# Attention scores from 32 rows of one copy of the queries, two units of two groups issued together

**Trace summary.** One profiled execution on the slowest core, in us unless ns is written; L12 is line 12 of the kernel. 1 busy time (PEld: TensorE's weight loads), 2 busy tenths in 40 slices (PEclk: granted clock), 3 DMA queues, 4 the chain that ended last, 5 costly groups with the idle time before them and its releaser, 6 DMA issues.

```text
span 7749.6 us, 147710 instructions
## 1 busy us (share of the span) xinstructions
PE 6952.8 (90%) x53876; PEld 3829.8 (49%) x53876; DVE 4854.1 (63%) x9455; ACT 3714.7 (48%) x6721; POOL 414.4 (5%) x164
## 2 busy tenths in 40 slices
PE   7998899998899998999988998889998899988897
PEld 4445555455454554544555544545455454544552
DVE  4666666656666666666666666666666666666665
ACT  4554444544445544455444454444554445544442
POOL 0000000000000000000000000000000000000000
PEclk9999999999999999999999999999999999999998
DMA  1000000000000000000000000000000000000000
GB/s 44 8 12 12 12 6 8 12 12 12 10 3 12 12 12 12 6 8 12 12 12 6 7 12 12 12 11 2 12 12 12 12 6 8 12 12 12 4 8 11
DMA packets 68401, 82.76 MB, mean 11 GB/s; under 512 B 13504, under 2 KB 66752, under 8 KB 67008
## 3 DMA queue, kind: packets, MB, share of 16 engines
q1 hardware_dynamic: 67520, 71.38, 3.5%
HBM read 19.94 MB, written 12.85 MB: 4 GB/s over the span
## 4 chain that ended last, share of the span: by engine, by line
PE 74%; DVE 13%; issue 6%; ACT 4%; SPq 1%; DMA 1%; DVEq 0%; ACTq 0%
PE lbank L587 40%; PE wbank L587 27%; PE wbank L697 5%; DVE lrs L1177 1%; DVE mx L1135 1%; SPq L563 1%; DMA xsb<-lxparts 1%; DVE qf L1234 1%; ACT qs L935 1%; PE wbank L725 1%; ACT lrs L972 1%; DVE qf L1224 1%; PE wbank L617 1%; ACT rs L928 0%; DVE vbd L1125 0%
## 5 line engine op out<-in xcount | busy, mean ns | idle before, releaser
L945 ACT ACTIVATE pts<-wbank 98x452 f32<-98x452 f32 x1024 | 556.7, 544 | 992.4 <-PE wbank L697 992.1
L587 PE MATMUL wbank<-kbd,qs 128*49 128x196 f32 x8192 | 931.8, 344 | 47.7 <-DVE pr L1137 47.7
L977 ACT ACTIVATE ex<-lbank,cst 112x512 f32<-112x512 f32 x896 | 586.6, 684 | 603.5 <-PE lbank L587 599.7
L1210 DVE SCALAR_TENSOR_TENSOR kf<-ex,lbank 112x512 f32<-112x512 f32 x896 | 592.0, 685 | 414.7 <-ACT ex L977 407.6
L1234 DVE TENSOR_TENSOR qf<-qf,lbank 128x392 f32<-128x392 f32 x1024 | 535.0, 558 | 444.7 <-PE lbank L587 435.6
L1135 DVE TENSOR_REDUCE mx<-wbank 113x8 f32<-113x392 f32 x1024 | 575.5, 562 | 289.4 <-PE wbank L587 262.9
L1026 POOL TENSOR_TENSOR kbd<-ks,cst 128x1568 f32<-128x1568 f32 x128 | 361.7, 2837 | 7053.8 <-DVE ks L1118 7053.8
L587 PEld LDWEIGHTS wbank<-kbd,qs 128*49 128x49 f32 x8192 | 488.1, 125 | 455.5 <-issue 260.4
L942 ACT ACTIVATE pr<-pr 113x392 f32<-113x392 f32 x1024 | 538.8, 526 | 350.4 <-DVE pr L1137 333.6
L984 ACT ACTIVATE ex<-lbank,cst 128x392 f32<-128x392 f32 x1024 | 552.2, 586 | 296.4 <-PE lbank L587 296.4
L1224 DVE SCALAR_TENSOR_TENSOR qf<-ex,lbank 128x392 f32<-128x392 f32 x1024 | 535.2, 559 | 227.3 <-ACT ex L984 227.3
(11 more groups left out here) (157 smaller groups left out, 10030.4 us busy)
## 6 DMA issues: line engine op xcount, KB each, us to landing
xsa<-lxparts SPq DMA_DIRECT2D x512, 49.0 KB, 1.9
xin<-x_dram SPq DMA_DIRECT2D x32, 392.0 KB, 3.9
xsb<-lxparts SPq DMA_DIRECT2D x256, 49.0 KB, 1.9
out_dram<-yo SPq DMA_DIRECT2D x32, 392.0 KB, 3.1
qf<-weights_dram SPq DMA_DIRECT2D x1, 1600.0 KB, 11.8
qf<-consts_dram SPq DMA_DIRECT2D x1, 1536.0 KB, 17.8
cst<-consts_dram SPq DMA_DIRECT2D x1, 1434.0 KB, 14.6
wts<-weights_dram SPq DMA_DIRECT2D x1, 1130.0 KB, 7.5
```

Of the source, the lines that this page charges most:

```text
L587: return nc.tensor.matmul(dst, lhsT, rhs, start=start, stop=stop)
L945: nc.scalar.activation(pts[:, u % 2, :, :], bank[0:2 * WTOK, :].rearrange("p (k q) -> p k q", k=4)[:, :, 0:PAIRQ], ACT.Copy)\
L977: nc.scalar.activation(ex[0:TILE, s[1] % 3, :], bank[0:TILE, :], ACT.Exp, bias=C("minus1", TILE)).then_inc(e_ready, 1)
L1210: V.scalar_tensor_tensor(out=kf[:, k % 4, :], in0=ex[0:TILE, k % 3, :], scalar=1.0, in1=lbank[lplace[("zk", k)][0]][0:TILE, :], op0=ALU.mi ...
```

**Timings so far.**

| what | value |
|---|---|
| median of 3 runs | 7748.77 us |
| the runs (the profile does not list its execution's time apart) | 7747.23 to 7760.32 us |
| span of the profiled execution | 7749.6 us |
| TensorE matmul busy | 6952.8 us (90%) |
| VectorE busy | 4854.1 us (63%) |
| ScalarE busy | 3714.7 us (48%) |
| GpSimd busy | 414.4 us (5%) |
| mean granted TensorE clock | 0.976 |
| the chain that ended last | TensorE 74%, VectorE 13%, issue 6%, ScalarE 4% |

**Reference program.**

```python
def wmsa(x, wqkv, bqkv, wp, bp, n_heads, mask=None):
    b, nw, n, c = x.shape                      # n = 49 tokens of a window, c = 32
    dh = c // n_heads                          # 8
    qkv = (x @ wqkv + bqkv).reshape(b, nw, n, 3, n_heads, dh)
    qkv = jnp.transpose(qkv, (3, 0, 1, 4, 2, 5))
    q, k, v = (qkv[0], qkv[1], qkv[2])
    attn = jnp.einsum('bwhnd,bwhmd->bwhnm', q, k) * dh ** (-0.5)
    if mask is not None:
        attn = attn + mask[None]
    attn = jax.nn.softmax(attn, axis=-1)
    out = jnp.einsum('bwhnm,bwhmd->bwhnd', attn, v)
    return out_tokens(out) @ wp + bp           # heads joined again
```

**Patch.**

`qs` has one copy of the queries, unmasked and made by one activation instead of four. A score matmul takes the 32 partitions of its group, from `qs` and from `kbd`. The scores of units u and u+1 are issued in one go at even u, into both score banks, with their matmuls alternating; the order of the units is such that these two are the same windows of two neighbouring groups. The mask matmuls take the same 32 rows, so the mask's four rows are placed in each group's partitions once. `hs` no longer shares `qs`, and `pr` has four buffers instead of three.

```diff
@@ buffers
-        qs = sb("qs", [128, 2, GROUPS, HALF])
+        qs = sb("qs", [128, 2, HALF])
...
-        pr = sb("pr", [PAIRQ, 3, 2 * HEADS * WTOK])
+        pr = sb("pr", [PAIRQ, 4, 2 * HEADS * WTOK])
...
-        hs = qs[:, 0, :, :]
+        hs = sb("hs", [128, GROUPS, HALF])
...
-        qbias = sb("qbias", [128, 2, GROUPS])
+        qbias = sb("qbias", [128, 2, 1])
...
@@ which group and which half of the windows a unit holds
+        def unit_of(u):
+            return 2 * (u // 4) + u % 2, u // 2 % 2
...
@@ sync engine, once, before the loop
+            sp.wait_ge(packs_early, 32)
+            a, b = CONSTS.at["maskq"][0], CONSTS.at["maskk"][0] + CONSTS.at["maskk"][1]
+            for g in range(1, GROUPS):
+                sp.dma_start(cst[32 * g:32 * g + 4, a:b], consts[0:4, a:b]).then_inc(masks_placed, 16)
...
@@ TensorE, window()
                 elif kind == "scores":
                     _, t, j, u = s
-                    if u < UNITS:
-                        g = u // 2
+                    if u < UNITS and u % 2 == 0:
                         if u == 0:
                             pe.wait_ge(qs_ready, nth(n, 4, 2 * t + j))
                             pe.wait_ge(kbd_ready, nth(n, 4, 2 * t + j))
-                        bank = w_claim(pe, n, ("s", t, j, u))
-                        for pp in range(2):
-                            for m in range(2):
-                                wc = 4 * (u % 2) + 2 * pp + m
-                                dst = bank[64 * m:64 * m + WTOK, pp * HEADS * WTOK:(pp + 1) * HEADS * WTOK]
-                                low, right = g == GROUPS - 1 and j == 1, wc == WCOLS - 1
-                                cut = t == 1 and (low or right)
-                                last = mm(dst, qs[:, j, g, wc * WTOK:(wc + 1) * WTOK], kbd[:, j, wc, :, :], stop=not cut)
-                                if cut:
-                                    kindno = {(True, False): 0, (False, True): 1, (True, True): 2}[(low, right)]
-                                    last = mm(dst, C("maskq")[:, kindno * WTOK:(kindno + 1) * WTOK],
-                                              C("maskk")[:, kindno * HEADS * WTOK:(kindno + 1) * HEADS * WTOK],
-                                              start=False)
-                        last.then_inc(w_fill(("s", t, j, u)), 1)
+                        scores_of_pair(n, t, j, u)
...
-                                                       pr[:, (u - 2) % 3, k * 2 * WTOK:(k + 1) * 2 * WTOK], ident[0:PAIRQ, 0:PAIRQ])
+                                                       pr[:, (u - 2) % 4, k * 2 * WTOK:(k + 1) * 2 * WTOK], ident[0:PAIRQ, 0:PAIRQ])
...
-                        g = y // 2
+                        g, wide_half = unit_of(y)
...
+            def scores_of_pair(n, t, j, u):
+                banks = [w_claim(pe, n, ("s", t, j, u + i)) for i in range(2)]
+                last = [None, None]
+                for pp in range(2):
+                    for i in range(2):
+                        g, wide_half = unit_of(u + i)
+                        rows = slice(32 * g, 32 * g + 32)
+                        for m in range(2):
+                            wc = 4 * wide_half + 2 * pp + m
+                            dst = banks[i][64 * m:64 * m + WTOK, pp * HEADS * WTOK:(pp + 1) * HEADS * WTOK]
+                            low, right = g == GROUPS - 1 and j == 1, wc == WCOLS - 1
+                            cut = t == 1 and (low or right)
+                            last[i] = mm(dst, qs[rows, j, wc * WTOK:(wc + 1) * WTOK], kbd[rows, j, wc, :, :], stop=not cut)
+                            if cut:
+                                kindno = {(True, False): 0, (False, True): 1, (True, True): 2}[(low, right)]
+                                last[i] = mm(dst, C("maskq")[rows, kindno * WTOK:(kindno + 1) * WTOK],
+                                             C("maskk")[rows, kindno * HEADS * WTOK:(kindno + 1) * HEADS * WTOK],
+                                             start=False)
+                for i in range(2):
+                    last[i].then_inc(w_fill(("s", t, j, u + i)), 1)
...
@@ ScalarE, window()
-                    for g in range(GROUPS):
-                        last = nc.scalar.activation(qs[:, j, g, :], bank[:, 0:HALF], ACT.Identity, bias=qbias[:, t, g:g + 1],
-                                                    scale=C("qscale")[:, g:g + 1])
-                    last.then_inc(qs_ready, 1)
+                    nc.scalar.activation(qs[:, j, :], bank[:, 0:HALF], ACT.Identity, bias=qbias[:, t, 0:1], scale=DH ** -0.5).then_inc(qs_ready, 1)
                 elif kind == "scores":
                     _, t, j, u = s
                     if 1 <= u <= UNITS:
                         act.wait_ge(d_ready, nth(n, 32, 16 * t + 8 * j + u - 1))
-                        nc.scalar.activation(pr[:, (u - 1) % 3, :], pr[:, (u - 1) % 3, :], ACT.Exp).then_inc(p_ready, 1)
+                        nc.scalar.activation(pr[:, (u - 1) % 4, :], pr[:, (u - 1) % 4, :], ACT.Exp).then_inc(p_ready, 1)
...
@@ VectorE
-                V.tensor_scalar(qbias[:, t, :], C("qscale"), bias[:, t, 0:1], None, ALU.mult)
+                V.tensor_scalar(qbias[:, t, :], bias[:, t, 0:1], DH ** -0.5, None, ALU.mult)
...
-                        V.tensor_tensor(pr[:, u % 3, :].rearrange("p (a k) -> p a k", k=WTOK), sc,
+                        V.tensor_tensor(pr[:, u % 4, :].rearrange("p (a k) -> p a k", k=WTOK), sc,
```

More of the change, by code:

```diff
@@ L394, in build @@
         packs_early, packs_late = sem("packs_early"), sem("packs_late")
+        masks_placed = sem("masks_placed")
         setup_pe, setup_dve = sem("setup_pe"), sem("setup_dve")
@@ L607, in _ @@
             pe.wait_ge(bias_placed, 16 * PARTS)
+            pe.wait_ge(masks_placed, 16 * (GROUPS - 1))
             ident = C("ident")
@@ L707, in window @@
                         pe.wait_ge(pts_ready, nth(n, 32, 16 * t + 8 * j + y))
-                        g = y // 2
+                        g, wide_half = unit_of(y)
                         for pp in range(2):
-                            slot = 2 * (2 * (y % 2) + pp) + g % 2
+                            slot = 2 * (2 * wide_half + pp) + g % 2
                             for hp in range(2):
                                 for m in range(2):
-                                    wc = 4 * (y % 2) + 2 * pp + m
+                                    wc = 4 * wide_half + 2 * pp + m
                                     wide = 64 if m == 0 else WTOK
```

**Estimate beforehand.** TensorE was taken as the bound: 410 us from scores, 80 from masks and 20 from ScalarE make 510 us off 7749, with 140 us lost again to waits, so about 7380 us, range 7270 to 7540.

**After the run.** The edit cost 3.0% of the run time.

The changed kernel takes 7989.58 us (median of 4 runs, 7966.6 to 8022.47) where the kernel before took 7752.46 us beside it: a ratio of 1.0303, with a 95% interval of 1.0279 to 1.0327. It is 3% slower; 7380 us was forecast.

What follows compares the result with a forecast made beforehand.

Steps and rivals of the forecast that it cites:

- TensorE bounds the kernel where the change acts, and four tiles of a pair run together: Score matmuls: TensorE busy 34.30 of 36.00 us; a pair takes 0.80 to 0.90 us instead of 1.6, saving 410 us.
- The masks come mostly in pairs and give another 80 us: Masks' matmuls on TensorE, 197.8 us in series: mostly paired, so some 80 us more go.
- ScalarE is not the bound, so its three saved activations bring little: ScalarE loses three of four activations in 128 places, 260 us; only 20 us counted, for queries no longer waiting.
- A quarter to a third of the gain, 140 us, comes back as waits: With TensorE denser, loops for keys and queries show as waits; 140 us of the 510 us gain is lost.
- The loops that the prediction named: Loops through exp and VectorE for keys and queries, said to show as waits once TensorE is denser.
- The streaming per matmul is left as it is: TensorE's matmuls: the change keeps each one's amount of streaming and lets twice as many run side by side.
- The way to the slower side: strips don't overlap, and each switch costs a drain of 0.1 us: Row strips on TensorE: none of the 490 us comes, 1024 switches cost 0.1 us each; about 7830 us, slower 0.05.

**Why the prediction was wrong.**

The main cause: 32-row score matmuls keep TensorE's granted clock down, and the rest of the change costs 3.0% by itself. Without its strips, as pairs of 128-row matmuls, the change took the clock from 0.976 to 0.951 and the kernel to 7991.8 us. The strips then shortened the scores' busy time by 363 us, took the clock on to 0.893, and left the time at 7989.6 us: the lower clock ate all that they won.

The prediction had these steps.

- *TensorE bounds the kernel where the change acts, and four tiles of a pair run together.* Right. At 2.4 GHz a pair of units takes 0.82 us from its start to that of the next work, where one unit took 0.80, and the scores' busy time fell from 931.8 to 594.9 us, by 337 us where 410 was forecast. The clock alone covers that shortfall: 2279 of the 8192 score records, some 143 of 512 pairs, lie wholly in stretches at 1.2 GHz, where a pair takes 1.49 us from start to start. That makes some 96 us (an estimate from these rows).
- *The masks come mostly in pairs and give another 80 us.* Wrong in size: 197.8 to 188.8 us. By the kernel's own conditions 8 of the 15 mask matmuls of an image have a partner in the other row strip. At 2.4 GHz the masks' busy time is 135 ns a record against 202 before, but 692 of the 960 records ran at 1.2 GHz, at 221 ns.
- *ScalarE is not the bound, so its three saved activations bring little.* Its busy time fell by 244 us (3714.7 to 3470.6). No run took this edit alone; the time gives no sign of it.
- *A quarter to a third of the gain, 140 us, comes back as waits.* Too small, and looked for in one place. The loops that the prediction named did grow: the largest wait on the queries of the linear attention went from 39.0 to 79.2 us. The larger one is a wait that it didn't name. With pairs of ordinary 128-row matmuls and no strips the kernel took 7991.8 us beside 7764.5 (ratio 1.0299, 1.0272 to 1.0326): about 230 us. TensorE was idle for 161 us more and the clock was 0.951, with 153 falls instead of 70. The wait for the second score bank, freed by the subtraction of the unit right before, was 241.0 us against 47.7. With the pair issued later in the step, that wait halved and the time stayed at 7989.0 us, as others grew. This kernel also had the change's order of units, its one copy of the queries and its buffers, so what in it costs the time, beyond this one wait, is open.
- *The streaming per matmul is left as it is.* This is the step that failed, by what it left out: every duration was taken at 2.4 GHz, and no term stood for the clock. With nothing but 32 rows in place of 128 in the scores and their masks, no pairs and no new wait, the kernel took 8406.4 us beside 7755.1 (ratio 1.0824, 1.0797 to 1.0851) at a clock of 0.873. A unit of scores still took 0.87 us at 2.4 GHz there, so those 650 us are the clock's: the transposes, which the edit doesn't touch, went from 608.9 to 747.5 us. The edit the other way agrees: the changed kernel with strips of 64 rows (where each unit sums two groups' products) has the same score time (586.4 us) and the same wait (244.9 us), but a clock of 0.923, and takes 7850.1 us instead of 7989.6.
- *The way to the slower side: strips don't overlap, and each switch costs a drain of 0.1 us.* Neither happened in the changed kernel: a pair takes 0.88 us at 2.4 GHz, and the transposes start 0.82 us after its start. No run shows a cost of 0.1 us a switch. The side was reached by another way, so the 0.05 that it was given says nothing for this reasoning.

The strips' part of the account, from pairs of 128-row matmuls (7991.8 us) to strips of 32 rows (7989.6 us): scores and masks fall by 363 and 29 us of busy time (957.9 to 594.9, 217.8 to 188.8). Five untouched groups rise by 335 us: transposes 608.1 to 707.3, products with the values 660.5 to 748.7 and 556.9 to 625.9, keys times values of the linear attention 491.6 to 525.8, the spread of its denominators 450.1 to 494.4. Of the other untouched groups some rise and some stay. In all TensorE's busy time goes from 7026.0 to 7046.0 us and its idle time from 958.1 to 945.7. Busy times of groups overlap somewhat, so their sum need not be the span's.

The Trainium skill (TensorE: Matmul & The Clock Gate, Part 1, What's actually happening) has the clock at one of two levels, set by how busy TensorE has been. The two levels are in the trace (0.50 and 1.00), and the falls come after waits. But the busy share that a profile prints doesn't tell the clock: with 32-row scores one unit at a time, TensorE was busy for 25.00 of 25.00 us at 0.50, and its share of the span rose from 90% to 92% while the clock fell from 0.976 to 0.873. By these runs the rows that the matmuls cover count: with few of them it stays down longer after a fall (16.0 us in the mean against 5.3).

**What to carry to other kernels.**

Before a matmul is cut to fewer rows, price the clock for the whole of TensorE's work around it and not only the matmul: here a gain of 337 us in one group met losses of 40 to 98 us in each of six groups that nobody had touched (transposes 98, products with the values 92 and 72). Multiplying by zeros in full-height matmuls can be the cheaper form on a kernel that TensorE bounds: it took 7755 us where the same units with 32 rows took 8406. Taller strips (64 rows instead of 32) had the same overlap with a smaller loss of clock, but 7850.1 us was still 1.2% over the kernel beside it, and each unit summed two groups' products, which a real kernel would have to mask with zeros again. When two units are issued together, look up who frees the second buffer, and what stands ahead of that in its engine's order: a claim that used to look two units back now looks one back, and here it met a chain of small VectorE instructions once an image.

**What the runs showed of the hardware.**

- Equal order, equal durations at 2.4 GHz and a higher busy share, yet a lower clock: with 32 rows instead of 128 in the scores and their masks, 0.976 to 0.873. With pairs: 0.951 at 128 rows, 0.923 at 64, 0.893 at 32.
- Falls to 1.2 GHz followed waits of TensorE (129 of 130 in the run with single units and 32 rows). A stretch at 1.2 GHz lasted 5.3 us in the mean in the kernel before, and with pairs 5.0 us at 128 rows, 9.6 at 64 and 13.8 at 32.
- Where 32-row scores alternated with 128-row masks, all ran one after the other and the two column ranges no longer overlapped: starts 0.82 us apart at 1.2 GHz, the masks' group at 367.7 us, against 244.3 us when both had 32 rows. Without the mixture the kernel took 8406.4 us instead of 8560.7.
- Sixteen records in four tiles (two row strips, two column ranges) took 0.88 us at 2.4 GHz, against 0.87 us for eight records in two column ranges.
